# An attention and routed feed-forward layer on eight cores: six input buffers in front, and the last 256 queries in two halves

**Profile.** One profiled execution on the slowest core, in us unless ns is written; L12 is line 12 of the kernel. 1 busy time (PEld: TensorE's weight loads), 2 busy tenths in 40 slices (PEclk: granted clock), 3 DMA queues, 4 the chain that ended last, 5 costly groups with the idle time before them and its releaser, 6 DMA issues.

```text
span 1447.3 us, 43388 instructions; the slowest of 8 cores (1437.5 to 1447.3 us)
## 1 busy us (share of the span) xinstructions
PE 1328.5 (92%) x17136; PEld 817.5 (56%) x17136; DVE 709.0 (49%) x1663; ACT 1047.0 (72%) x1139; POOL 419.8 (29%) x585
## 2 busy tenths in 40 slices
PE   5878999999999999999988999989999999999863
PEld 2335676666666666665555555655555555556431
DVE  0452343323232333333224667676767667667654
ACT  0355777777777777777767888878888888887541
POOL 3120111100010000000004655655556555556431
PEclk9999999999999999999999999999999999999886
DMA  9931112202020110022942122311222221122020
GB/s 146 203 119 47 36 39 67 69 15 57 15 64 24 42 44 27 24 77 57 128 109 79 54 74 75 118 61 66 75 91 67 87 75 66 62 67 89 31 74 29
DMA packets 66103, 99.40 MB, mean 69 GB/s; under 512 B 30080, under 2 KB 41728, under 8 KB 65392
## 3 DMA queue, kind: packets, MB, share of 16 engines
q1 hardware_dynamic: 56784, 82.51, 18.2%
q0 software_dynamic: 8832, 13.06, 6.4%
q10 hardware_dynamic: 288, 1.05, 0.2%
HBM read 76.56 MB, written 33.09 MB: 76 GB/s over the span
## 4 chain that ended last, share of the span: by engine, by line
PE 76%; DVE 8%; issue 5%; ACT 5%; DMA 3%; POOL 2%; DVEq 0%; ACTq 0%; POOLq 0%; SPq 0%
PE fb L372 34%; PE sc L1059 17%; PE av L1089 15%; ACT p_sb L1076 4%; PE fb L424 4%; DVE gt L877 2%; DMA wl_sb<-wl 1%; PE sc L372 1%; PE fb L834 1%; DVE x L795 1%; PE fb L759 1%; PE av L372 1%; ACT xn L270 1%; PE sc L1061 1%; PE fb L317 1%
## 5 line engine op out<-in xcount | busy, mean ns | idle before, releaser
L1076 ACT ACTIVATE p_sb<-sc 128x1024 bf16<-128x1024 f32 x1024 | 992.1, 1024 | 267.3 <-PE sc L1061 264.6
L1089 PEld LDWEIGHTS av<-v_sb,p_sb 128*128 128x128 bf16 x8192 | 321.3, 98 | 98.0 <-issue 4.1
L1059 PE MATMUL sc<-q_sb,k_sb 64*128 64x256 bf16 x2048 | 331.2, 272 | 17.9 <-ACT p_sb L1076 16.4
L1089 PE MATMUL av<-v_sb,p_sb 128*128 128x65 bf16 x8192 | 340.4, 193 | 0.5 <-ACT p_sb L1076 0.5
L1061 PE MATMUL sc<-q_sb,k_sb 64*128 64x256 bf16 x2048 | 333.4, 273 | 0.0
L1059 PEld LDWEIGHTS sc<-q_sb,k_sb 64*128 64x128 bf16 x2048 | 144.3, 94 | 86.2 <-issue 50.1
L261 POOL TENSOR_SCALAR rsa<-sta 128x1 f32<-128x1 f32 x32 | 7.2, 226 | 544.9 <-DVE sta L256 404.7
L1061 PEld LDWEIGHTS sc<-q_sb,k_sb 64*128 64x128 bf16 x2048 | 140.9, 94 | 0.0
L372 PE MATMUL fb<-bw_sb,x3fm 128*128 128x512 bf16 x488 | 139.2, 388 | 1.0 <-DVE x3fm L246 0.9
L372 PE MATMUL fb<-wo_sb,ut 128*128 128x512 bf16 x480 | 132.7, 383 | 2.9 <-DVE rT L1107 1.5
L372 PE MATMUL fb<-xfm,wq_sb 128*128 128x512 bf16 x512 | 129.5, 381 | 0.0
(11 more groups left out here) (190 smaller groups left out, 1485.1 us busy)
## 6 DMA issues: line engine op xcount, KB each, us to landing
xst<-x SPq DMA_DIRECT2D x64, 512.0 KB, 4.5
out<-y_sb SPq DMA_DIRECT2D x32, 512.0 KB, 3.1
urow<-u_scr SPq DMA_DIRECT2D x30, 256.0 KB, 4.7
u_scr<-u SPq DMA_DIRECT2D x64, 64.0 KB, 2.3
q_scr<-kq SPq DMA_DIRECT2D x32, 128.0 KB, 2.7
q_sb<-q_scr SPq DMA_DIRECT2D x4, 1024.0 KB, 7.0
u_scr<-u_sb SPq DMA_DIRECT2D x8, 512.0 KB, 3.4
wkT_sb<-wkT POOLq DMA_DIRECT2D x8, 256.0 KB, 13.0
```

The source lines that it names most:

```text
L1059: t.matmul(sc[slot][:, ci * 256:(ci + 1) * 256], k_sb[0:64, j, c * 128:(c + 1) * 128], qa[0:64], start=True, stop=True, tile_position=(0, 0))
L1076: exp_tok[g] = P.op("S", lambda a: a.activation(ps[:], sc[slot][:], AF.Exp, bias=-SHIFT, scale=1.0), tok, av_tok.get(g - 4))
L1089: r = t.matmul(av[u % 2][:, o:o + 65], ps[:, h * 512 + ci * 256 + qh * 128:h * 512 + ci * 256 + (qh + 1) * 128], v_sb[:, j, c * 130 + h * ...
```

**Starting point.**

- time, median of 3: 1450.06 us (1449.22 to 1450.44)
- the profiled execution: 1448.89 us, slowest core's span 1447.3 us
- busy, of the span: TensorE 92%, ScalarE 72%, VectorE 49%, GpSimd 29%
- chain that ended last: TensorE 76%, VectorE 8%, issue 5%, ScalarE 5%, DMA 3%, GpSimd 2%
- exponentials: 1024, 1024 ns each

**Task.**

```python
def attn(x):                      # 16 heads of 64
    q = x @ Wq + bq
    k = (x @ Wk + bk) @ Wl + bl
    v = (x @ Wv + bv) @ Wl + bl
    out = softmax(q k^T / 8) v    # per head, over 2048 keys
    return out @ Wo + bo
def ffn(x):
    base = x @ base_W.T + base_b
    shared = (x @ shared_A.T) @ shared_B.T           # rank 16
    gate = softmax(x @ router_W.T + router_b)        # 6 experts, the best 2 kept
    routed = sum over the 2 kept of gate' * (x @ routed_A[e].T) @ routed_B[e].T
    return base + shared + routed
x = x + layernorm(attn(layernorm(x)))
x = x + layernorm(ffn(layernorm(x)))
```

**Patch.** In the front stage there are six input buffers and four normalised ones, the first six loads are issued at once, and tile t+2 is normalised before tile t is transposed. The added buffers lie on memory that later serves `q0_sb`, `p_sb` and `kq`.

At the end, the last 256 queries of the second sequence are taken as two halves of 128, each over all eight pairs of heads, in units of four steps (scores against 512 keys at a time, the exponential still 128 x 1024). The first half gives tile NT-2, whose work is put with that of tiles NT-4 and NT-3 among the attention steps of the second half; what is left of it is issued in the waits of the last tile. For the last tile alone the norm is applied and added in two column halves, and its output is stored in two halves; all other tiles use GpSimd for both. The rate of quanta is 5.5 in the last 15 rounds.

```diff
+        xst += [at("xst%d" % (3 + i), 168448 + 4096 * i, [D], F32) for i in range(3)]
+        xn += [at("xn%d" % (2 + i), 197120 + 2048 * i, [D], BF16) for i in range(2)]
...
-        xload = {"n": 0, "free": [None] * 3}
+        xload = {"n": 0, "free": [None] * 6}
 
         def load_x(seq, t, *toks):
-            slot = xload["n"] % 3
+            slot = xload["n"] % (6 if state["p0"] else 3)
             xload["n"] += 1
             return slot, P.dma("Y", qx[slot], xst[slot][:], dx[seq, t * 128:(t + 1) * 128, :],
                                xload["free"][slot], *toks)
 
-        xn_free = [None, None]
+        xn_free = [None] * 4
+        xn_slot = {}
...
-            ring4, xs = n % 4, n % 2
+            ring4, xs = n % 4, n % (4 if state["p0"] else 2)
+            xn_slot[n] = xs
...
-        for t in range(3):
+        for t in range(6):
             pre_x(0, t)
 
         def ln0(t):
             if t < 16:
                 ln_of[0, t] = ln_in(0, t)
-                if t + 3 < 16:
-                    pre_x(0, t + 3)
+                if t + 6 < 16:
+                    pre_x(0, t + 6)
...
-            ln0(t + 1)
+            ln0(t + 2)
             tr_in(ln_of[0, t], t // 4, t % 4)
 
         fold_first()
         fold_bias("k", 0)
         for i in range(NCH):
             run(fold_group("k", wkT_sb, wkl_sb, i, 1))
-            if i == 6:
-                ln0(0)
+            if i > 5:
+                ln0(i - 6)
...
+        p0_free = [xload["free"][3:6]]
+        for i in range(4):
+            kq_free[i] = xn_free[2 + i // 2]
...
+            if n >= NT - 2:
+                return n in u_last and clock["m"] >= u_last[n][1] + 1
+            return (n // 2 in u_tok and len(u_tok[n // 2][1]) == (8 if n < 16 else 1)
+                    and clock["m"] >= u_tok[n // 2][2] + 1)
...
-            if state["tail"]:
-                yt = ln_apply("S", kind, n % 4, out[:], out[:], rt)
-
-                def add_x():
-                    done(P.op("V", lambda v: v.tensor_tensor(out[:], out[:], x[:], ALU.add), yt, *toks))
-                if n >= NT - 2:
-                    adds.append(add_x)
-                else:
-                    add_x()
-            else:
+            if n < NT - 1:
                 yt = ln_apply("G", kind, n % 4, out[:], out[:], rt)
-                done(P.op("G", lambda g: g.tensor_tensor(out[:], out[:], x[:], ALU.add), yt, *toks))
+                done(P.op("G", lambda g: g.tensor_tensor(out[:], out[:], x[:], ALU.add), yt, *toks), None)
+                return
+
+            def half(i):
+                o, r = out[:, i * 512:(i + 1) * 512], x[:, i * 512:(i + 1) * 512]
+                yt = ln_apply("S", kind, n % 4, o, o, rt)
+                adds.append(lambda: done(P.op("V", lambda v: v.tensor_tensor(o, o, r, ALU.add), yt, *toks), i))
+            half(0)
+            half(1)
 
         def flush():
-            adds.pop(0)()
+            while adds:
+                adds.pop(0)()
...
+                        lo, hi = (0, D) if half is None else (half * 512, (half + 1) * 512)
+                        y_free[ys] = P.dma("Y", qy[ys], dout[seq, t * 128:(t + 1) * 128, lo:hi],
+                                           y_sb[ys][:, lo:hi], tok2)
...
+        n_mid = len(filler)
+        a, b, c, d = range(NT - 4, NT)
         add(lambda: tr_u(c), 2.0, lambda: u_ready(c))
-        add(lambda: tr_u(d), 2.0)
-        filler += z_group(c, 0) + z_group(c, 1) + z_group(d, 0)
-        add(flush)
-        filler += z_group(d, 1)
-        add(lambda: ln3(c))
-        add(flush)
-        add(lambda: tr3(c), 2.0)
-        add(lambda: ln3(d))
-        filler += h_group(c)
-        add(lambda: tr3(d), 2.0)
-        add(lambda: gate_a(c))
-        add(lambda: gate_b(c))
-        filler += h_group(d)
-        add(lambda: tr_h(c), 0.25)
-        filler += y_group(c, 0)
-        add(lambda: gate_a(d))
-        add(lambda: gate_b(d))
-        filler += y_group(c, 1)
-        add(lambda: tr_h(d), 0.25)
-        filler += y_group(d, 0)
-        add(flush)
-        filler += y_group(d, 1)
-        add(flush)
+        gates(a, 0)
+        z0 = held(z_group(c, 0), past(("u", c), 1))
+        filler += z0[:4] + t3_of(b) + z0[4:]
+        gates(a, 1)
+        z1 = z_group(c, 1)
+        filler += z1[:4] + th_of(a) + z1[4:]
+        y0, y1 = y_of(a, 0), y_of(a, 1)
+        filler += y0[:4] + h_of(b) + y0[4:] + y1[:2]
+        add(lambda: ln3(c), 0.0, past(("z", c), 3))
+        filler += y1[2:]
+        gates(b, 0)
+        filler += t3_of(c)
+        gates(b, 1)
+        y0, y1 = y_of(b, 0), y_of(b, 1)
+        filler += y0[:2] + th_of(b) + y0[2:5] + h_of(c) + y0[5:] + y1
+        n_keep = len(filler)
+        gates(c, 0)
+        gates(c, 1)
+        filler += th_of(c) + y_of(c, 0) + y_of(c, 1)
+        n_keep = len(filler) - n_keep
+
+        def last_tile():
+
+            def drain(keep, units=1e9):
+                while len(filler) > keep and units > 0:
+                    units -= filler[0][0]
+                    filler.pop(0)[1]()
+
+            tr_u(d)
+            drain(0, 3.0)
+            run(z_group(d, 0))
+            run(z_group(d, 1))
+            drain(n_keep - 3)
+            flush()
+            ln3(d)
+            drain(0)
+            tr3(d)
+            run(h_group(d))
+            y0, y1 = y_group(d, 0), y_group(d, 1)
+            run(y0[:8])
+            gate_a(d)
+            gate_b(d)
+            run(y1[:8])
+            tr_h(d)
+            run(y0[8:])
+            run(y1[8:])
+            flush()
 
 
...
+        NU = 120
+
         def where(g):
-            u, s = divmod(g, 8)
-            if u < 64:
-                return u, s, 0, u % 8, u // 8
-            return u, s, 1, (u - 64) // 8, u % 8
+
+            if g < 8 * NU:
+                u, s = divmod(g, 8)
+                if u < 64:
+                    return u, s, s == 7, 0, u % 8, u // 8, None
+                return u, s, s == 7, 1, (u - 64) // 8, u % 8, None
+            u, s = divmod(g - 8 * NU, 4)
+            return NU + u, s, s == 3, 1, 7, u % 8, u // 8
 
         def qk(g):
-            u, s, seq, tq, j = where(g)
+            u, s, _, seq, tq, j, half = where(g)
             slot = g % 2
             qa = (q0_sb[j % 2][:, tq * 256:(tq + 1) * 256] if seq == 0 else
                   q_sb[(tq // 2) % 2][:, j, (tq % 2) * 256:(tq % 2 + 1) * 256])
+            n, w = (2, 256) if half is None else (4, 128)
+            if half is not None:
+                qa = qa[:, half * 128:(half + 1) * 128]
 
             def mm(t):
-                for ci in range(2):
-                    c = 2 * s + ci
-                    t.matmul(sc[slot][:, ci * 256:(ci + 1) * 256], k_sb[0:64, j, c * 128:(c + 1) * 128],
+                for ci in range(n):
...
+                    t.matmul(sc[slot][:, ci * w:(ci + 1) * w], k_sb[0:64, j, c * 128:(c + 1) * 128],
                              qa[0:64], start=True, stop=True, tile_position=(0, 0))
-                    r = t.matmul(sc[slot][:, 512 + ci * 256:512 + (ci + 1) * 256],
+                    r = t.matmul(sc[slot][:, 512 + ci * w:512 + (ci + 1) * w],
...
+            u, s, end, seq, tq, j, half = where(g)
             ps = p_sb[g % 4]
+            n, w, nq = (2, 256, 2) if half is None else (4, 128, 1)
...
+            elif j == 7 and half is not None:
+                u_last[NT - 2 + half] = (mul_tok[u], clock["m"])
...
-            return min(max(left + part2, 0.0) / max(NM - 10.0 - m, 1.0), 6.0)
+            if m < NM - 15:
+                return min(max(left + part2, 0.0) / (NM - 15.0 - m), 6.0)
+            return 5.5
...
-        bfree[4], bfree[5] = mul_tok[NSTEP // 8 - 2], mul_tok[NSTEP // 8 - 1]
-        ring["list"] = [6, 7, 0, 1, 2, 3, 4, 5]
-        while filler:
-            assert filler[0][2] is None or filler[0][2]()
-            filler.pop(0)[1]()
+        bfree[4], bfree[5] = mul_tok[NU + 14], mul_tok[NU + 15]
+
+        ring["list"], ring["n"] = [0, 1, 2, 3, 4, 5, 6, 7], 0
+        last_tile()
```

More of the change, by code:

```diff
@@ L188, in build_nc @@
         qrow = [P.new("qrow%d" % i) for i in range(NCH)]
-        qx = [P.new("qx%d" % i) for i in range(3)]
+        qx = [P.new("qx%d" % i) for i in range(6)]
         qkq = [P.new("qkq%d" % i) for i in range(4)]
@@ L312, in tr_in @@
             pb = bank(b).bitcast(BF16)
-            xs = n % 2
+            xs = xn_slot[n]
             def mm(t):
@@ L341, in evict @@
                     q0_ev[mo, sl] = ev_bias("V", q0_sb[mo % 2][:, sl * SLT:(sl + 1) * SLT], pa, bcols[:, mo:mo + 1],
-                                            0.125, tok, q0_last.get(mo - 2), c_tok)
+                                            0.125, tok, p0_free if mo == 1 else q0_last.get(mo - 2), c_tok)
                     return q0_ev[mo, sl]
@@ L694, in build_nc @@
         u_tok = {}
+        u_last = {}
         u_free = [None, None]
@@ L698, in build_nc @@
         res = {}
-        z_out = {}
+        z_out, z_half = {}, []
         fb_tok = {}
@@ L736, in u_ready @@
```

(110 more changed lines are left out.)

**Effect.** The edit saved 2.2% of the run time.

The kernel with the change takes 1417.8 us (median of four; 1416.42, 1416.75, 1418.81 and 1546.47) against 1449.9 us before. The ratio is 0.9776, with a 95% interval of 0.9756 to 0.9795: 32 us less, or 2.2%. The profiled execution took 1416.75 us; before it was 1448.89 us.

A forecast was written before the change was run, and what follows sets the result against it. Where the change acts, chains of short operations were taken to bound the kernel, with TensorE waiting. From 1450 us, 14 in front and 8 net at the end come off: 1428 us, range 1417 to 1439.

The forecast's parts named there:

- 14 us from the front: Front stage: about 12 us of TensorE's waits go, plus 2 us of matmuls at the low clock.
- 8 from the end: Behind the attention loop: 15 us of waits and matmuls go, less 5 us moved matmuls and 2 us weight loads.
- the remaining waits and the low clock: Front: about 12 of 18.5 us of waits go, the rest stays as weight loads share DMA until about 60 us.
- 2 us of slow matmuls: Front: matmuls running at the low clock behind TensorE's waits, 2 us gained.
- The fear for the DMA supply: Front stays bound by DMA supply and gains nothing; with dearer matmuls at the end, about 1458 us; slower 0.03.
- The attention loop passed the front's gain on: Attention loop after the front: paced by TensorE and ScalarE, it passes the front's gain on whole.
- 36 us behind the loop for one tile: End: one tile's chain alone takes 36 us instead of 51.5 us for two; 15 us go.
- the second tile's router matmul: End, before the change: the second tile's router matmul was said to start at 1420.27.
- the worst for TensorE: End, before the change: in the worst ten us TensorE is busy for 1.96 us at clock 0.50.
- 5 us for the other tile's matmuls: Last attention steps: moved wide matmuls and transposes, about 9 us at full clock, partly fill idle TensorE; 5 us charged.
- 2 us for the narrow score matmuls: Last attention steps: halved query columns double only the scores' weight loads over 64 steps; 2 us charged.
- the chain's gain: End: with one of two tiles finished earlier, 15 us of waits and matmuls go.

**Why the prediction was right, and where it was too low.**

The prediction was 1428 us with a range of 1417 to 1439, the measured time is 1417.8: faster, as forecast, and at the very edge of the range. Three of its four runs took 1416.4, 1416.8 and 1418.8 us, so two of them lie below 1417; that the median falls inside is luck. The prediction expected 14 us from the front and 8 from the end, 22 in all; it is 32. Both mechanisms were right, and both terms were too small.

**Main cause, the front.** In front, TensorE transposes tiles of x between weight folds and waited 18.5 us in ten waits for the normalised tile; with the change it waits 3.0 us in three. The front's edits alone took the kernel from 1448.8 to 1427.8 us, 21.0 of the 32 us. Within it, the second tile normalised ahead is the larger part: with six buffers but one tile ahead the first exponential came 3.2 us earlier than before, with three buffers and two tiles ahead 12.4 us, with both 17.8 us. The prediction named both, and the mechanism was right: the tile's chain (statistics, GpSimd's three short operations, ScalarE's application, 4.6 us) did not fit into one gap between transposes, and mostly fits into two. Buffers alone do little because VectorE works in order: in the chain before, a tile's statistics (89.42 us) stand behind VectorE's eviction of the weight fold ahead of them (88.81 us), and a tile that is loaded earlier does not start them earlier.

**The step that was mis-sized: the remaining waits and the low clock.** The prediction said that about 12 of the 18.5 us would go, and not all, because weight loads share the DMA engines until 60 us, and with them 2 us of slow matmuls. On the slowest core 15.5 us went, and the slow matmuls gave more. The chain before has these groups of eight matmuls of 512 columns:

```profile
65.75 3.33 PE av L372 x8
...
82.77 1.73 PE av L372 x8
...
95.04 3.41 PE av L372 x8
...
117.44 3.30 PE sc L372 x8
```

and the chain after only one such slow group:

```profile
78.44 1.74 PE sc L377 x8
...
87.67 3.44 PE sc L377 x8
```

The same eight matmuls take 1.73 us at 2.4 GHz and 3.3 to 3.4 us at 1.2 GHz (before, the granted clock is 0.50 from 94 to 99 us and 1.00 from 104 to 114 us). On this core the slow groups of before stand behind the longest idle times of TensorE: 3.2 us before the first, 3.15 us before the second, 2.06 and 0.94 us with only eight transposes between them before the third. Two fewer slow groups are worth about 3.3 us. The one that is left after stands behind 0.98 us of waiting and 1.6 us of matmuls with one column, which every version has. The Trainium skill, "TensorE: Matmul & The Clock Gate", section "HAM oscillation — how this bites in real kernels", describes the same: gaps in TensorE's work bring the lower clock, and it is the matmuls after them that pay. The trace agrees for the three groups of before. But a wait does not always bring the low clock: in the same execution cores 0 and 5 waited as long in total and had waits of 3.2 and 3.4 us, and their granted clock is 1.00 from 30 to 130 us. What decides between them is not shown here.

Over all eight cores the front adds up. The waits for the normalised tile went from 18.1 to 3.1 us in the mean, and the clock's shortfall times the time, from 33 us to the first exponential, from 3.6 to 0.6 us (an estimate from the clock rows). That is 18.0 us together, against the 17.8 us by which the first exponential came earlier. Of the 3.8 us above the predicted 14, 3 are waits and about 1 is clock. The front's edits alone gave more still: the first exponential came 19.3 us earlier, the attention loop, where the prediction expected nothing, was 3.1 us shorter, and 1.0 us was lost behind it.

The fear for the DMA supply was too large: in the kernel after the DMA engines are busy throughout from 60 to 80 us at 262 GB/s, where it was 175 GB/s in that stretch before, and VectorE waits only 1.9 us for loads. Before, their busy share in that stretch was 0.64: there was time to spare, and loads that were asked for earlier could use it.

**The attention loop passed the front's gain on.** The gain was passed on whole, as predicted. That the loop took 1264.7 us after and 1264.5 before is two effects that happen to cancel: with the front's edits alone it was 3 us shorter, about half of that from a higher granted clock near its end and the rest unexplained, and the end's edits made it about 3 us longer.

**The end: the chain of one tile.** The prediction estimated 36 us behind the loop for one tile instead of 51.5 for two. It is 38.8 instead of 52.2 in the mean of the cores, 13.4 us less where 15 were expected. The prediction takes 1420.27 us for the start of the second tile's router matmul; that is the transposes ahead of it, and the router follows at 1422.22. It also calls the ten us from 1410 the worst for TensorE, while in the last ten TensorE does nothing at all. Neither enters the sum. Running the last queries in halves without moving any tile left the kernel at 0.9998 of its time before (interval 0.9987 to 1.0010), so the gain comes with the tile that is gone from the chain, and not with the halves as such.

**The price of the moved work.** The prediction charged 5 us for the other tile's matmuls in the loop and 2 us for the narrow score matmuls. The loop grew by 2.9 to 3.3 us when the end's edits were added to a kernel, and the narrow matmuls alone cost it 0.6 us: 85 ns per matmul of 128 columns against 173 ns for 256. This term was too high by about 4 us, and the chain's gain too high by about 2 us. So the end's edits alone brought 9.9 us, where 8 were forecast: two errors that partly cancel.

**What the end did not need.** Applying, adding and storing the last tile's norms in two column halves is worth nothing that can be measured: without it the kernel took 1416.7 us, with it 1417.8.

**What the new order costs the last tile.** The two tiles before it still use GpSimd for their last norm behind the loop, and each meets the last tile's chain once. This is read from the trace and no run took it away. The gate's sum of two numbers on VectorE and the second-last tile's addition on GpSimd, in the timeline after:

```profile
1399.12 2.34 POOL L788 TENSOR_TENSOR y_sb<-y_sb,x 128x1024 f32<-128x1024 f32 x1
1399.17 0.17 DVE L885 MAX8 gt<-gt 128x8 f32<-128x8 f32 x1 [0.59 <-ACT gt L871]
1399.45 2.04 DVE L886 TENSOR_TENSOR gt<-gt 128x1 f32<-128x1 f32 x1
```

An operation on one column per partition is shown for 2.04 us, where the same one took 0.16 us before at 1422.26, and it ends at 1401.49, with GpSimd's addition at 1401.46. The last tile's gate chain, on which its last matmuls wait, is later by about 1.9 us. Earlier, the aggregated statistics are ready at 1384.84, and GpSimd starts on them at 1386.43, behind the addition of the tile before that ends at 1386.33, where elsewhere in this chain it starts 0.16 us after them: another 1.4 us. Together they are larger than the 1.6 us by which the chain's gain was over-estimated. Whether the time falls by them when those norms go to another engine stays open.

**What to carry to other kernels.**

Where an engine waits for a chain of short operations, count how many of its own gaps the chain needs and start it that many gaps ahead; more buffers behind the same distance bring little (3.2 us here, against 12.4 us for the distance, 17.8 us for both). Waits of TensorE in front of dense matmuls can cost more than the wait, when the matmuls behind them run at the low clock; count such groups on every core, since here two of eight had none, and add them at their measured length. A chain that two last tiles share at the end is shortened by finishing one earlier, and its work is cheap inside a loop that has idle time on TensorE; the fine splitting of the last operations should be priced with their fixed cost first.

**What the runs showed of the hardware that was not expected.**

Short VectorE operations stretch while GpSimd adds two tensors from SBUF. The addition of two 128x1 columns took 2.04 and 1.34 us, and 0.16 us at the same place before, at 1422.26, when GpSimd was idle. The Trainium skill, "SBUF — State Buffer", section "SBUF: two separate sides", says that VectorE with two SBUF inputs and a GpSimd operation that reads SBUF exclude each other for the whole instruction. The trace agrees: the 2.04 us end within 0.03 us of GpSimd's. It is not only operations with two inputs. A cast of 128x2 numbers, 0.15 us at its shortest, took 2.07 us in five places of the kernel after, each time until GpSimd's addition ended:

```profile
1057.94 2.07 DVE L891 CAST gt<-gi 128x2 f32<-128x2 uint32 x1
1057.64 2.35 POOL L788 TENSOR_TENSOR y_sb<-y_sb,x 128x1024 f32<-128x1024 f32 x1
```

The reciprocal of one column just ahead of it, at 1057.86 and inside the same addition, took its usual 0.16 us.

For the score matmuls, which run in pairs of 64 rows side by side, the cost went with the columns down to 128, with a weight load each: 85 ns of TensorE's time against 173 ns at 256 columns. ScalarE's application of the norm did not halve with its columns: 0.80 us for 512 and 1.25 us for 1024, which is about 0.35 us of fixed cost.
